# Edge pass of a graph layer: a tile's continued-row selection and the products of the visits' end values made by ScalarE instead of VectorE

## The chip, the cores and the metric

The kernel runs on one core of one Trainium2 chip. The metric is the device time of one execution, in microseconds. PE is TensorE, ACT is ScalarE, DVE is VectorE, POOL is GpSimd, SP is the engine that issues most DMAs.

## The reference

The layer adds three things to 6,250 rows of 256 values: a graph attention over 100,000 edges sorted by destination, a linear attention, and a mixture of eight experts. The part around the change is the graph attention, cut to what matters:

```
h_src = h[src]
h_dst = h[dst]
alpha = einsum(h_src, a_src) + einsum(h_dst, a_dst)
enc = relu(edge_attr @ edge_W.T + edge_b).reshape(-1, H, D)
alpha = alpha + sum(enc * h_dst, axis=-1)
alpha = where(alpha >= 0, alpha, 0.2 * alpha)
amax = segment_max(alpha, dst)
ex = exp(alpha - amax[dst])
denom = segment_sum(ex, dst)
out = segment_sum(h_src * (ex / denom[dst])[..., None], dst)
```

There are 8 heads (H) of 32 values (D). Divisions by the denominator come after the pass: the kernel sums `ex` beside each head's values, so a row has 8 x 33 = 264 values (ROW).

## The kernel before, in words

The program is a sequence of stages: tables for the edges, node rows, linear attention, the edge pass (`edge_pass`, from about 400 to about 1,610 us), the gate, and the experts. The change lies in `edge_pass` alone.

**Work.** The edges are cut into visits of 128 edges, two of which (a pair) belong to one tile of 128 destination nodes. A batch is 8 pairs or 16 visits (VB); there are 55 batches (NBATCH), numbered n. In a batch every engine walks four quarters q = 0 to 3, each with the pairs 2q and 2q+1. The batches overlap as a pipeline written out by hand: while the engines do the first part of batch n (`new`: encoding, fetching, multiplying, reducing to logits), they do the middle part of batch n-1 (`met`: running maxima and exponents) and the last part of batch n-2 (`old`: weighting and summing). The text of `batch(...)` of each engine fixes its order; an engine executes in that order, and waits on semaphores. Twelve batches are the body of a hardware loop (LONG), which is run four times (TURNS); a few batches stand before and behind it.

**First part.** PE multiplies edge attributes (`encode`, L860) into `ps_enc`; ACT makes `enc` of it with a Relu (`encoded`, L781); PE fetches the destinations' rows by a product with one-hot columns (`fetch`, L873) into `ps_hd`; DVE makes the one-hot columns (`one_hot`, L948), multiplies (`multiply`, L957) and reduces (`reduce`, L962). `ps_enc` is one buffer for two visits: `encode` of pair p waits until `encoded` of pair p-1 is done.

**Middle part.** PE turns the logits (`turn_logits`, L892). DVE makes two running maxima over each visit (`scans`, L1002 and L1004), the second into `best`. Then `visit_ends` (tile `ends`) is made: for each visit v and end e, `of_visit[:, v, e] * best[:, e * 127]` (L1006). PE spreads these among the visits (`meet_ends`, L897), DVE takes the maxima over visits in `across_visits` (L1011 to L1020) and writes `shifted`; ACT takes exponents (L805), PE turns them back (`turn_back`, L902 and L904) into `ps_ex`.

**Last part.** DVE multiplies gathered source rows with exponents (`weigh`, L970), PE sums them with one-hot rows (`collect`, L885) that ACT makes from distances (`distances`, L789, and `hot_rows`, L800), and DVE adds the sums to the accumulators (`accumulate`, L980). POOL issues the gathers of source rows (L756); each group of four waits for a `weigh`. Where the first visit of a batch continues a tile of the batch before, old sums fade: `first_rows` makes `row_sel`, a one-hot row matrix of the node at which the batch begins (L1024), ACT makes `fade_by_h` (L809 to L814), PE multiplies the two (`meet_fades`, L911), and DVE applies it (`fade_first`, L986).

Of the kernel before, what the change touches and what calls it, by code (L numbers as in the profile page):

```python
# [21 lines left out]
ALU = mybir.AluOpType  # L22
ACT = mybir.ActivationFunctionType
AX = mybir.AxisListType

P = 128
# [21 lines left out]
VB = 2 * PB  # L48
# [598 lines left out]
def edge_pass(nc, k):  # L647


    with ExitStack() as ctx:  # L650
        sb, ps, sem = allocators(nc, ctx)
# [15 lines left out]
        best = sb("best", [P, P])  # L667
        ends = sb("visit_ends", [P, VB, 2])
# [4 lines left out]
        rise = sb("rise", [P, 1])  # L673
        fade = sb("fade", [P, 1])
        row_sel = sb("row_sel", [P, P])
        fade_by_h = sb("fade_by_h", [P, H])
        ps_hd = ps("ps_hd", [P, 4, 512])
        ps_enc = ps("ps_enc", [P, 2, C])
# [13 lines left out]
        logits_step, logits_ready, turned, best_step, ends_ready, ends_met = (  # L692
            sem("logits_step"), sem("logits_ready"), sem("logits_turned"), sem("best_step"), sem("ends_ready"), sem("ends_met"))
        shifted_ready, rise_ready, exp_ready, fade_ready, ex_turned = (
            sem("shifted_ready"), sem("rise_ready"), sem("p_exp_ready"), sem("fade_ready"), sem("ex_turned"))
        sel_ready, fade_spread, fade_met, faded = sem("sel_ready"), sem("fade_spread"), sem("fade_met"), sem("faded")
        weighted_ready, away_ready, onehot_f_ready, summed, added = (
            sem("weighted_ready"), sem("away_ready"), sem("onehot_f_ready"), sem("summed"), sem("added"))
# [66 lines left out]
        @block.scalar  # L765
        def _(act):
            act.sem_inc(hd_done, 4)
            act.sem_inc(enc_taken, 1)
            act.sem_inc(prod_done, 2)
            act.sem_inc(reduced, 2)  # L770
            act.sem_inc(shifted_ready, 3)
            act.sem_inc(logits_ready, 3)
            act.sem_inc(faded, 1)
            act.sem_inc(weighted_ready, 12)
            act.sem_inc(summed, 4)

            def encoded(n, p):
                w = n * PB + p
                act.wait_ge(enc_done, w + 1)
                act.wait_ge(prod_done, w + 1)  # L780
                nc.scalar.activation(enc[:, p % 2].rearrange("p v (h d) -> p v h d", d=HW)[:, :, :, 0:D],  # L781
                                     ps_enc[:, :, :].rearrange("p v (h d) -> p v h d", d=D), ACT.Relu).then_inc(enc_taken, 1)

            def distances(n, q, pair):
                for b in range(2):
                    v = 2 * pair + b
                    if b == 0 and pair == 0:
                        act.wait_ge(onehot_f_ready, n * 4 + (q + 1))
                    nc.scalar.activation(away[:, v, :], k.iota_row[:, :], ACT.Abs, scale=-1.0,  # L789
                                         bias=k.local_col[:, bass.ds(n * VB + (4 * q + v), 1)]).then_inc(away_ready, 1)  # L790

            def sources(n, s):
                act.wait_ge(logits_ready, n + 1)
                nc.scalar.copy(src_idx[s][:, :], k.src_col[:, bass.ds(n * VB, VB)]).then_inc(idx_ready, 1)

            def hot_rows(n, q):
                act.wait_ge(away_ready, n * VB + (4 * q + 4))
                act.wait_ge(summed, n * PB + (2 * q + 2))
                a = 4 * (q % 2)
                nc.scalar.activation(onehot_f[:, a:a + 4, :], away[:, :, :], ACT.Relu, scale=-1.0, bias=1.0).then_inc(onehot_f_ready, 1)  # L800

            def exponents(m):
                act.wait_ge(shifted_ready, m + 4)
                act.wait_ge(ex_turned, m + 1)
                nc.scalar.activation(ex_t[:, :], shifted[:, :], ACT.Exp).then_inc(exp_ready, 1)  # L805

            def fades(m):
                act.wait_ge(weighted_ready, m * 4 + 12)
                nc.scalar.activation(rise[:, :], ps_ends[:, 1:2], ACT.Relu, scale=-1.0, bias=best[:, 0:1]).then_inc(rise_ready, 1)  # L809
                act.wait_ge(rise_ready, m + 1)  # L810
                nc.scalar.activation(fade[:, :], rise[:, :], ACT.Exp, scale=-1.0).then_inc(fade_ready, 1)
                act.wait_ge(fade_ready, m + 1)
                act.wait_ge(fade_met, m + 1)
                nc.scalar.activation(fade_by_h[:, :], k.ident[:, 0:H], ACT.Copy, scale=fade[:, 0:1]).then_inc(fade_spread, 1)  # L814

            def batch(n, j, new, met, old, ahead):
                for q in range(4):
                    for pair in range(2):
                        if new:
                            encoded(n, 2 * q + pair)  # L820
                        if ahead and q == 0 and pair == 0:
                            sources(n + 1, (j + 1) % 3)
                        if met and q == 3 and pair == 1:
                            exponents(n - 1)
                        if old and q < 3:
                            distances(n - 2, q + 1, pair)
                        if met and q == 3:
                            distances(n - 1, 0, pair)
                    if old and q < 3:
                        hot_rows(n - 2, q + 1)  # L830
                    if met and q == 3:
                        hot_rows(n - 1, 0)
                        fades(n - 1)

            act.sem_inc(ex_turned, 1)
            act.sem_inc(fade_met, 1)
            act.sem_inc(onehot_f_ready, 1)
            for s in range(3):
                sources(s, s)
            batch(0, 0, True, False, False, False)  # L840
            batch(1, 1, True, True, False, False)
            batch(2, 2, True, True, True, True)
            with act.Fori(0, TURNS) as it:
                for j in range(LONG):
                    batch(it * LONG + (3 + j), j % 3, True, True, True, True)
            for n in range(TAIL, NBATCH):
                batch(n, n % 3, True, True, True, n < NBATCH - 1)
            batch(NBATCH, NBATCH % 3, False, True, True, False)
            batch(NBATCH + 1, (NBATCH + 1) % 3, False, False, True, False)

        @block.tensor
        def _(pe):
# [39 lines left out]
                nc.tensor.transpose(ps_alpha[:, :], alpha[:, s].rearrange("p v h -> p (v h)"), k.ident[:, :]).then_inc(turned, 1)  # L892

            def meet_ends(m):
                pe.wait_ge(ends_ready, m + 1)
                pe.wait_ge(weighted_ready, m * 4 + 11)
                nc.tensor.matmul(ps_ends[:, 2:2 * VB + 2], k.same_h[:, :], ends[:, :, :].rearrange("p v t -> p (v t)"),  # L897
                                 start=True, stop=True).then_inc(ends_met, 1)
# [44 lines left out]
        def _(dve):  # L943
# [54 lines left out]
            def scans(m, s, turn):  # L998
                dve.wait_ge(turned, m + 1)
                dve.wait_ge(masks_in[s], turn * 16 + 16)  # L1000
                reset = masks[s][:, 2 * P:3 * P + 1]
                nc.vector.tensor_tensor_scan(fwd[:, :], reset[:, 0:P], ps_alpha[:, :], FAR, ALU.add, ALU.max).then_inc(best_step, 1)  # L1002
                dve.wait_ge(best_step, m * 6 + 1)
                nc.vector.tensor_tensor_scan(best[:, ::-1], reset[:, 1:P + 1][:, ::-1], fwd[:, ::-1], FAR, ALU.add, ALU.max).then_inc(best_step, 1)  # L1004
                dve.wait_ge(best_step, m * 6 + 2)
                nc.vector.tensor_tensor(ends[:, :, :], k.of_visit[:, :, :], best[:, 0:P:P - 1].unsqueeze(1).to_broadcast([P, VB, 2]),  # L1006
                                        ALU.mult).then_inc(ends_ready, 1)

            def across_visits(m, s):
                dve.wait_ge(ends_met, m + 1)  # L1010
# [7 lines left out]
                                                   ALU.add, ALU.max).then_inc(best_step, 1)  # L1018
                dve.wait_ge(best_step, m * 6 + 6)
                nc.vector.tensor_tensor(shifted[:, :], ps_alpha[:, :], best[:, :], ALU.subtract).then_inc(shifted_ready, 1)  # L1020

            def first_rows(m):
                dve.wait_ge(fade_met, m + 1)
                nc.vector.tensor_scalar(row_sel[:, :], k.iota_row[:, :], k.first_at[:, bass.ds(m, 1)], None, ALU.is_equal).then_inc(sel_ready, 1)  # L1024

            def batch(n, j, turn, new, met, old, older):
                s, s1, s2 = j, (j + 2) % 3, (j + 1) % 3
# [2 lines left out]
                for q in range(4):  # L1030
# [20 lines left out]
                    if met and q == 1:  # L1051
                        scans(n - 1, s1, turn if j > 0 else turn - 1)
                    if met and q == 2:
                        across_visits(n - 1, s1)
                    if met and q == 3:
                        first_rows(n - 1)
                    if new:
                        reduce(n, q, s)
                    if new and q == 3 and not (isinstance(n, int) and n == NBATCH - 1):
# [6 lines left out]
            dve.wait_ge(set_up, 3)  # L1066
            one_hot(0, 0)
            batch(0, 0, 0, True, False, False, False)
            batch(1, 1, 0, True, True, False, False)
            batch(2, 2, 0, True, True, True, False)  # L1070
# [1082 lines left out]
```

## Time and profile before

| | |
|---|---|
| median of 3 runs | 2607.03 us (2604.45 to 2614.2) |
| the profiled execution's own time | 2607.36 us |
| its span, first to last instruction | 2605.6 us |
| busy over the span | PE 80%, DVE 70%, PE weight loads 63%, POOL 48%, ACT 46% |
| `row_sel` on DVE (L1024) | 55 instructions, 282 ns each |
| `visit_ends` on DVE (L1006) | 55 instructions, 195 ns each |

The busy shares are means over the whole program. The edge pass is the stretch in which the 40 slices of the page show DVE at 8 to 9 tenths or more. In a list of instructions by time a row gives the start, the busy time, the engine, line and operation, and in brackets how long the engine sat idle before it and what ended that. Successive instructions of an engine can overlap: one can start before the end shown for the one ahead of it.

### The profile page before, as it was taken

The page shows a single profiled execution, that of the slowest core. Times are in us where ns is not written, and L with a number is a line of the kernel's source. Part 1 is how long each engine was busy: PE and PEld are TensorE (multiplying, and loading weights), DVE is VectorE, ACT ScalarE, POOL GpSimd, SP SyncE. Part 2 cuts the span into 40 slices and gives each one's busy share as a digit, 9 for nine tenths or more (in the row PEclk, how much of TensorE's full clock was granted, in tenths as well). Part 3 has the DMA queues.
Part 4 walks back from the last instruction along what each step waited for, and adds up shares of the span by engine and source line. Part 5 has one row for each costly group of instructions (what it writes and reads, how often), then busy time and mean ns, then how long its engine had stood idle before and what let it go on. Part 6 is the DMA issues. An engine that isn't in the chain of part 4 may idle for free. (4 is left out here: it accounts for less than half of the span.)

```text
span 2605.6 us, 54781 instructions
## 1 busy us (share of the span) xinstructions
PE 2082.6 (80%) x12614; PEld 1640.6 (63%) x12615; DVE 1834.3 (70%) x3976; ACT 1190.1 (46%) x3068; POOL 1257.6 (48%) x1412
## 2 busy tenths in 40 slices
PE   0397667777777778777877776878999999999994
PEld 0265435555555555555555554477989898989983
DVE  4688979999899989998999998772333333333331
ACT  0165615555555555555555554533333333333331
POOL 3022027777677766766677661052333343433331
PEclk9998889999999999999999998989999999999997
DMA  8234058777677767777778773744222222222224
GB/s 211 73 140 128 1 170 239 221 222 221 192 212 214 213 194 211 210 207 204 203 215 237 210 210 86 238 151 114 33 37 35 35 35 35 35 35 36 34 37 113
DMA packets 236040, 367.73 MB, mean 141 GB/s; under 512 B 48175, under 2 KB 183867, under 8 KB 235513
## 3 DMA queue, kind: packets, MB, share of 16 engines
q0 software_dynamic: 63232, 155.47, 25.4%
q1 hardware_dynamic: 164797, 200.65, 25.1%
q10 hardware_dynamic: 7788, 9.19, 1.2%
q8 instruction: 71, 1.16, 0.2%
q14 instruction: 152, 1.25, 0.2%
HBM read 316.04 MB, written 61.97 MB: 145 GB/s over the span
## 5 line engine op out<-in xcount | busy, mean ns | idle before, releaser
L756 POOL DMA_INDIRECT rows<-h_rows,row_idx x880 | 843.9, 959 | 352.9 <-issue 245.0
L885 PE MATMUL ps_sum<-weighted,onehot_f 128*128 128x264 f32 x1760 | 459.0, 404 | 199.6 <-DVE arena L980 169.0
L781 ACT ACTIVATE enc<-ps_enc 128x512 f32<-128x512 f32 x440 | 262.8, 597 | 521.9 <-PE ps_enc L860 515.5
L885 PEld LDWEIGHTS ps_sum<-weighted,onehot_f 128*128 128x128 f32 x1760 | 306.0, 193 | 297.8 <-ACT onehot_f L800 159.9
L1917 PE MATMUL e_ps_ht<-e_rows_t,w_now 128*128 128x128 f32 x3360 | 401.1, 278 | 0.0
L873 PE MATMUL ps_hd<-hd,onehot 128*128 128x264 bf16 x2640 | 377.8, 280 | 26.7 <-DVE onehot L948 18.7
L1917 PEld LDWEIGHTS e_ps_ht<-e_rows_t,w_now 128*128 128x128 f32 x3360 | 386.4, 193 | 5.6
L1881 POOL DMA_INDIRECT node_out<-e_out,node_row x105 | 177.6, 1691 | 434.5 <-ACT e_out L1961 320.7
L1927 PE MATMUL e_ps_y<-arena,hidden_t 128*128 x1680 | 379.9, 379 | 0.0
L1927 PEld LDWEIGHTS e_ps_y<-arena,hidden_t 128*128 128x128 f32 x1680 | 311.0, 190 | 39.3
L957 DVE TENSOR_TENSOR prod<-enc,ps_hd 128x528 f32<-128x528 f32 x440 | 306.7, 698 | 22.0 <-PE ps_hd L873 15.4
L873 PEld LDWEIGHTS ps_hd<-hd,onehot 128*128 128x128 bf16 x2640 | 258.1, 99 | 80.0 <-issue 27.9
L789 ACT ACTIVATE away<-iota_row,local_col 128x128 f32<-128x128 f32 x880 | 299.8, 391 | 0.2
L970 DVE TENSOR_TENSOR weighted<-rows,ps_misc 128x1056 f32<-128x1056 f32 x220 | 274.1, 1246 | 18.1 <-issue 10.4
L962 DVE TENSOR_REDUCE alpha<-prod 128x32 f32<-128x1056 f32 x220 | 274.0, 1246 | 0.1
L2024 DVE TENSOR_SCALAR hidden_t<-e_ps_ht,b_cols 128x128 f32<-128x128 f32 x420 | 118.3, 344 | 218.8 <-PE e_ps_ht L1917 218.8
L1961 ACT ACTIVATE e_out<-e_ps_y,row_weight 128x256 f32<-128x256 f32 x105 | 49.8, 474 | 400.0 <-PE e_ps_y L1927 400.0
L860 PE MATMUL ps_enc<-enc_w,ea_t 128*128 128x256 bf16 x880 | 173.1, 279 | 32.2 <-issue 16.7
L980 DVE TENSOR_TENSOR arena<-arena,ps_sum 128x264 f32 x440 | 186.0, 423 | 4.4 <-DVE arena L980 2.9
L2007 DVE TENSOR_SCALAR e_rows<-e_rows 128x256 f32<-128x256 f32 x106 | 43.7, 412 | 187.3 <-DMA e_rows<-x_rows,from_row_now 187.3
L2029 DVE COPY w_now<-w_t 128x1024 f32 x106 | 74.7, 705 | 134.7 <-issue 134.7
L1871 POOL DMA_INDIRECT e_rows<-x_rows,from_row_now x106 | 107.7, 1016 | 86.0 <-POOL from_row_now L1868 82.2
(370 smaller groups left out, 2560.9 us busy)
## 6 DMA issues: line engine op xcount, KB each, us to landing
hd<-hd_part_rows SPq DMA_DIRECT2D x440, 198.0 KB
loc_row<-local_rows SPq DMA_DIRECT2D x110, 256.0 KB
w_raw<-in_W SPq DMA_DIRECT2D x16, 1024.0 KB
rows<-h_rows,row_idx POOLq DMA_INDIRECT x880
hd_part_rows<-h_parts SPq DMA_DIRECT2D x49, 198.0 KB, 2.1
h_rows<-h_row SPq DMA_DIRECT2D x49, 136.0 KB, 1.7
base_rows<-base_ring SPq DMA_DIRECT2D x49, 128.0 KB, 1.7
g_base<-base_rows SPq DMA_DIRECT2D x7, 896.0 KB
```

Of the source, the lines that this page charges most:

```text
L756: pool.indirect_dma_start(rows[s][:, v, :], None, k.h_rows[:, :], bass.IndirectOffsetOnAxis(ap=src_idx[s][:, v:v + 1], axis=0)).then_inc(r ...
L781: nc.scalar.activation(enc[:, p % 2].rearrange("p v (h d) -> p v h d", d=HW)[:, :, :, 0:D], ps_enc[:, :, :].rearrange("p v (h d) -> p v h ...
L789: nc.scalar.activation(away[:, v, :], k.iota_row[:, :], ACT.Abs, scale=-1.0, bias=k.local_col[:, bass.ds(n * VB + (4 * q + v), 1)]).then_i ...
L873: last = nc.tensor.matmul(ps_hd[:, 2 * (p % 2) + v, 0:ROW], onehot[half][:, c:c + P], hd[p % 4][:, i * ROW:(i + 1) * ROW], start=i == 0, s ...
L885: last = nc.tensor.matmul(ps_sum[p % 2][:, 0:ROW], onehot_f[:, b, :], weighted[:, b, :], start=v == 0, stop=v == 1)
L957: nc.vector.tensor_tensor(prod[:, b:b + 2, :], enc[:, p % 2], ps_hd[:, 2 * (p % 2):2 * (p % 2) + 2, 0:ROW], ALU.mult).then_inc(prod_done, 1)
L962: nc.vector.tensor_reduce(alpha[:, s, 4 * q:4 * q + 4, :].rearrange("p v h -> p (v h)"), heads(prod[:, b:b + 4, :].rearrange("p v c -> p ( ...
L970: nc.vector.tensor_tensor(weighted[:, b:b + 4, :].rearrange("p v (h d) -> p v h d", d=HW), rows[s][:, 4 * q:4 * q + 4, 0:ROW].rearrange("p ...
L980: nc.vector.tensor_tensor(k.acc[:, at, :], k.acc[:, at, :], ps_sum[p % 2][:, 0:ROW], ALU.add).then_inc(added, 1)
L1881: pool.indirect_dma_start(k.node_out[:, :], bass.IndirectOffsetOnAxis(ap=node_row[s][:, 0:1], axis=0), out[s][:, :], None, compute_op=ALU. ...
L1917: last = nc.tensor.matmul(ps_ht[n][:, m * P:(m + 1) * P], w1[s][:, 2 * a + n, m * P:(m + 1) * P], rows_t[s][:, a * P:(a + 1) * P], start=a ...
L1927: last = nc.tensor.matmul(ps_y[s][:, 0:C], hidden_t[s][:, m, :], k.w2_t[:, bass.ds(e * 4 + m // 2, 1), (m % 2) * C:(m % 2 + 1) * C], start ...
```

## The change

- DVE no longer makes `visit_ends`. ACT makes it in `visit_ends(m)`, with two instructions of 16 values per partition instead of one of 32: a Copy with `best[:, 0]` or `best[:, 127]` as the scale. It stands in quarter 2, right behind `encoded` of the quarter's first pair. PE's `meet_ends` waits for both.
- DVE no longer makes `row_sel`. ACT makes it in `first_rows(m)`, with two instructions: the distance `abs(first_at - iota)` into a new tile `sel_gap`, and `relu(1 - distance)` into `row_sel`. It stands at the end of quarter 2, behind `hot_rows`; on DVE it stood in quarter 3.
- The values are the same: the distances are whole numbers.

```
+            def visit_ends(m):
+                act.wait_ge(best_step, m * 6 + 2)
+                act.wait_ge(ends_met, m)
+                for e in range(2):
+                    nc.scalar.activation(ends[:, :, e], k.of_visit[:, :, e], ACT.Copy, scale=best[:, e * (P - 1):e * (P - 1) + 1]).then_inc(ends_ready, 1)
+
+            def first_rows(m):
+                act.wait_ge(sel_ready, m)
+                nc.scalar.activation(sel_gap[:, :], k.iota_row[:, :], ACT.Abs, scale=-1.0, bias=k.first_at[:, bass.ds(m, 1)]).then_inc(gap_ready, 1)
+                act.wait_ge(gap_ready, m + 1)
+                act.wait_ge(fade_met, m + 1)
+                nc.scalar.activation(row_sel[:, :], sel_gap[:, :], ACT.Relu, scale=-1.0, bias=1.0).then_inc(sel_ready, 1)
...
@@ scalar, batch
+                        if met and q == 2 and pair == 0:
+                            visit_ends(n - 1)
...
+                    if met and q == 2:
+                        first_rows(n - 1)
...
@@ tensor, meet_ends
-                pe.wait_ge(ends_ready, m + 1)
+                pe.wait_ge(ends_ready, 2 * m + 2)
...
@@ vector, scans
-                dve.wait_ge(best_step, m * 6 + 2)
-                nc.vector.tensor_tensor(ends[:, :, :], k.of_visit[:, :, :], best[:, 0:P:P - 1].unsqueeze(1).to_broadcast([P, VB, 2]),
-                                        ALU.mult).then_inc(ends_ready, 1)
...
@@ vector
-            def first_rows(m):
-                dve.wait_ge(fade_met, m + 1)
-                nc.vector.tensor_scalar(row_sel[:, :], k.iota_row[:, :], k.first_at[:, bass.ds(m, 1)], None, ALU.is_equal).then_inc(sel_ready, 1)
...
@@ vector, batch
-                    if met and q == 3:
-                        first_rows(n - 1)
```

The order on the engines moves at two places. On ACT, in quarter 2 of a batch inside the loop, from `encoded` of the first pair to `encoded` of the second, before:

```order
L781 ACTIVATE enc<-ps_enc 128x16x32
L788 REGISTER_ALU
L789 ISA
L789 ACTIVATE away<-iota_row,local_col 128x128
L789 ISA
L789 ACTIVATE away<-iota_row,local_col 128x128
L779 REGISTER_ALU
L781 ACTIVATE enc<-ps_enc 128x16x32
```

and with the change, from the same instruction to the `encoded` that opens quarter 3:

```order
L783 ACTIVATE enc<-ps_enc 128x16x32
L805 ISA
L808 ACTIVATE visit_ends<-of_visit,best 128x16 x2
L790 REGISTER_ALU
```

```order
L799 REGISTER_ALU
L802 ACTIVATE onehot_f<-away 128x512
L812 ISA
L812 ACTIVATE sel_gap<-iota_row,first_at 128x128
L815 ACTIVATE row_sel<-sel_gap 128x128
L781 REGISTER_ALU
L783 ACTIVATE enc<-ps_enc 128x16x32
```

Two `visit_ends` products now stand ahead of the second pair's `enc`, and the two instructions for `row_sel` ahead of the next quarter's first. On DVE, behind the second scan in quarter 1, before:

```order
L1003 ISA
L1004 SCALAR_TENSOR_TENSOR best<-visit_masks,fwd 128x128
L1005 REGISTER_ALU
L1006 TENSOR_TENSOR visit_ends<-of_visit,best 128x32
L962 TENSOR_REDUCE alpha<-prod 128x32
```

and with the change:

```order
L1022 ISA
L1023 SCALAR_TENSOR_TENSOR best<-visit_masks,fwd 128x128
L981 TENSOR_REDUCE alpha<-prod 128x32
```

The reduction now follows the scan directly, with no wait for the scan's result between them.

## Rows read from the trace of the kernel before

**Rows 1.** The page: busy us (share of the span) of each engine.

```profile
PE 2082.6 (80%) x12614; PEld 1640.6 (63%) x12615; DVE 1834.3 (70%) x3976; ACT 1190.1 (46%) x3068; POOL 1257.6 (48%) x1412
```

**Rows 2.** Busy time by stretch: length, then PE, PEld, DVE, ACT, POOL, PEclk, DMA.

```profile
801.57:823.13 21.56, 17.05 (x105) 12.46 (x104) 21.20 (x39) 12.60 (x33) 15.34 (x17) 1.00 0.74 213
...
1116.70:1120.10 3.40, 3.40 (x8) 2.60 (x9) 2.45 (x5) 0.27 (x1) 2.66 (x3) 0.50 0.74 207
```

**Rows 3.** Waits of DVE, 420 to 1600 us: total us, times, longest.

```profile
DVE prod L957 <- PE ps_hd L873: 12.0, 7, 2.2
DVE weighted L970 <- issue: 10.4, 3, 3.7
DVE weighted L970 <- PE ps_misc L904: 7.5, 6, 1.5
```

**Rows 4.** Timeline, quarters 1 and 2 of one batch, DVE, ACT, PE and POOL.

```profile
817.24 0.43 DVE L1004 TENSOR_TENSOR_SCAN best<-visit_masks,fwd 128x128 f32<-128x128 bf16 x1
817.70 0.19 DVE L1006 TENSOR_TENSOR visit_ends<-of_visit,best 128x32 f32<-128x32 f32 x1
...
817.81 1.25 DVE L962 TENSOR_REDUCE alpha<-prod 128x32 f32<-128x1056 f32 x1
...
818.34 0.60 ACT L781 ACTIVATE enc<-ps_enc 128x512 f32<-128x512 f32 x1 [2.71 <-PE ps_enc L860]
818.83 0.68 ACT L789 ACTIVATE away<-iota_row,local_col 128x128 f32<-128x128 f32 x2
818.97 1.25 DVE L970 TENSOR_TENSOR weighted<-rows,ps_misc 128x1056 f32<-128x1056 f32 x1
...
819.42 0.60 ACT L781 ACTIVATE enc<-ps_enc 128x512 f32<-128x512 f32 x1
...
820.27 0.41 PE L897 MATMUL ps_misc<-visit_ends,same_h 128*128 128x32 f32 x2 [0.21 <-DVE weighted L970]
821.03 0.95 POOL L756 DMA_INDIRECT rows<-h_rows,row_idx  x1 [0.93 <-DVE weighted L970]
821.08 0.70 DVE L957 TENSOR_TENSOR prod<-enc,ps_hd 128x528 f32<-128x528 f32 x1
...
822.28 0.95 POOL L756 DMA_INDIRECT rows<-h_rows,row_idx  x1 [0.30 <-issue]
...
823.59 0.60 ACT L781 ACTIVATE enc<-ps_enc 128x512 f32<-128x512 f32 x1 [2.33 <-PE ps_enc L860]
```

**Rows 5.** Timeline, quarter 3 into quarter 0, DVE and PE.

```profile
806.20 0.28 DVE L1024 TENSOR_SCALAR row_sel<-iota_row,first_at 128x128 f32<-128x128 f32 x1
...
806.39 1.25 DVE L962 TENSOR_REDUCE alpha<-prod 128x32 f32<-128x1056 f32 x1
...
807.47 0.30 PE L904 MATMUL ps_misc<-ident,ex_t 128*128 128x128 f32 x1
...
807.56 0.48 DVE L948 TENSOR_SCALAR onehot<-loc_row,iota_col 128x1024 bf16<-128x1024 bf16 x1
...
807.95 1.25 DVE L970 TENSOR_TENSOR weighted<-rows,ps_misc 128x1056 f32<-128x1056 f32 x1
...
808.28 0.84 PE L873 MATMUL ps_hd<-hd,onehot 128*128 128x264 bf16 x6 [0.28 <-DVE onehot L948]
...
809.24 0.70 DVE L957 TENSOR_TENSOR prod<-enc,ps_hd 128x528 f32<-128x528 f32 x1
```

**Rows 6.** Groups by line: ACT's nearest instructions.

```profile
L789 ACT ACTIVATE away<-iota_row,local_col 128x128 f32<-128x128 f32 x880 | 299.8, 391 | 0.2
...
L805 ACT ACTIVATE ex_t<-shifted_sb 128x128 f32<-128x128 f32 x55 | 16.6, 302 | 1.8 <-DVE shifted_sb L1020 1.8
L814 ACT ACTIVATE fade_by_h<-ident,fade 128x8 f32<-128x8 f32 x55 | 16.6, 301 | 1.8
```

**Rows 7.** Timeline, PE and DVE just behind the second stretch of rows 2.

```profile
1120.27 0.30 PE L904 MATMUL ps_misc<-ident,ex_t 128*128 128x128 f32 x1
...
1120.61 1.25 DVE L970 TENSOR_TENSOR weighted<-rows,ps_misc 128x1056 f32<-128x1056 f32 x1 [1.47 <-PE ps_misc L904]
```

More of the change, by code:

```diff
@@ L675, in edge_pass @@
         row_sel = sb("row_sel", [P, P])
+        sel_gap = sb("sel_gap", [P, P])
         fade_by_h = sb("fade_by_h", [P, H])
@@ L695, in edge_pass @@
             sem("shifted_ready"), sem("rise_ready"), sem("p_exp_ready"), sem("fade_ready"), sem("ex_turned"))
+        gap_ready = sem("sel_gap_ready")
         sel_ready, fade_spread, fade_met, faded = sem("sel_ready"), sem("fade_spread"), sem("fade_met"), sem("faded")
```

## The prediction

> **What bounds the kernel now.** I read the busy shares first [rows 1]. No engine is full over the whole program, and TensorE has the largest share, so this view alone would say that work taken from DVE is worth nothing. The change touches one stage, so I read that stage: the stretch from 801.57 to 823.13 us is one batch of the edge pass, 21.56 us long, and in it DVE is busy 21.20 us, ACT 12.60, PE 17.05 [rows 2]. The list of DVE's waits says the same over 1,180 us: DVE waited 12.0 us for `ps_hd`, 10.4 us behind nothing that the profile shows, and 7.5 us for the exponents that PE turns back, and little else [rows 3]. So DVE's instruction stream sets the length of a batch, and a piece taken from it shortens the batch, until another engine comes last.
>
> **What an instruction of DVE costs in the batch.** Busy times are not the price, since instructions overlap. In the timeline the reduction starts at 817.81 with 1.25 us of busy time, and the independent product after it starts at 818.97, that is 0.09 us before the end shown [rows 4]. An instruction that waits for its predecessor's result starts after its end: the second scan runs 817.24 to 817.67, and `visit_ends` starts at 817.70 [rows 4]. I therefore price by starts.
>
> **Removed from DVE, term 1: visit_ends.** From the second scan's start to the reduction's start are 817.81 - 817.24 = 0.57 us [rows 4]. With the product and its wait gone, the reduction depends on nothing in the scan, and starts 0.09 us before the scan's end: 0.43 - 0.09 = 0.34. Saved: 0.23 us a batch. No row shows a reduction directly behind a scan. If nothing overlapped there, 0.43 would stand and 0.14 be saved; if the product's whole busy time counted with the wait, 0.22. I take 0.23, since the reduction is as independent as the pair in the rows; 0.14 is the low end.
>
> The Trainium skill ("VectorE: DVE Perf Modes", The DRAIN you can't avoid) says that the next instruction doesn't start until the pipeline is empty, and that a semaphore costs nothing extra. Taken so, this term would be 0.14 us and the whole gain about 5 us less. The rows above speak against it, as the start at 818.97 precedes an end at 819.06 and the waiting one at 817.70 doesn't.
>
> **Removed from DVE, term 2: row_sel.** It starts at 806.20 and the reduction behind it at 806.39 [rows 5]: 0.19 us a batch. The next two things on the path must keep up. `weigh` at 807.95 waits for L904, whose end is shown at 807.77, 0.18 us before [rows 5]; in a batch where DVE did wait for it, `weigh` (1120.61) followed that end (1120.57) by 0.04 us [rows 7]. So `weigh` can move forward by 0.14 us only, as the `collect` ahead of it on PE waits for an accumulation that stands ahead of `row_sel` on DVE, and doesn't move. But behind it `multiply` at 809.24 isn't released by `weigh`: that started at 807.95 and would free DVE at 807.95 + 1.25 - 0.09 = 809.11. It waits for PE's fetch, which starts at 808.28 behind the one-hot columns (807.56 to 808.04) and ends at 809.12 [rows 5]. These columns are DVE's and move by the full 0.19 us, so `multiply` does too, to 809.05, and `weigh` at 807.81 leaves DVE free at 808.97. I take 0.19 us; the low end is 0.14, if PE's own sequence holds the fetch as it would hold `weigh`.
>
> **Added to ACT, in quarter 2.** Two products of 16 values with a scale from memory. The nearest row is `fade_by_h` (8 values, same form), 301 ns [rows 6]; overlapped as ACT's others, 0.2 to 0.3 us each, so 0.4 to 0.6 us together. They are queued ahead of two distances and the second pair's `enc`. ACT is free for them at about 818.85, 1.2 us after the scan ended, so they don't wait for it. Who waits behind: `meet_ends` on PE started at 820.27, held by a `weigh` [rows 4], and the products are done by 819.5. The second pair's `enc` (819.42 to 820.02) becomes 0.5 us late, 820.5; the `multiply` that needs it started at 821.08 and now starts at 820.85. Cover left: 0.3 us. Cost nothing. If the cover went, each further 0.1 us on ACT would be 0.1 us of the batch.
>
> **Added to ACT, at the end of quarter 2.** The distance costs as L789, 391 ns, the Relu as a 128-value instruction without pointer, 302 ns, with a small wait between [rows 6]: 0.7 us. ACT idled 2.33 us before the next `enc` at 823.59 [rows 4]. The first edit takes 0.5 us of that, DVE's earlier release of PE 0.23 us, and this 0.7: 0.9 us are left. `row_sel` is needed only by `meet_fades` in the next batch's quarter 0. Cost nothing.
>
> **The others.** PE has the same matmuls, and one more increment to wait for. POOL's gathers are 1.25 us apart when nothing holds them, 16 in a batch: 20.0 us, while at 821.03 it waited 0.93 us for a `weigh` [rows 4]; a batch of 21.14 us still leaves it about 1 us. No DMA changes.
>
> **The sum.** A full batch becomes 21.56 - 0.23 - 0.19 = 21.14 us. Of 55 batches, 9 have a stall of DVE at `weigh`, right after `row_sel` (3 and 6 times [rows 3]); that stall ends on PE's side and swallows term 2. So 46 x 0.42 + 9 x 0.23 = 19.3 + 2.1 = 21.4 us; less 0.3 us for the last two batches, where DVE isn't full and the way over ACT lies open. 2607.36 - 21.1 = 2586.3 us against the profiled execution, which is 0.3 us above the median of the runs. I say **2586 us**, 0.8% faster.
>
> **The rivals.**
>
> A. *Less than the whole of the terms.* No overlap behind the scan, and PE holding the q3 part: 46 x (0.14 + 0.14) + 9 x 0.14 = 14.1 us, 2593 us. The one overlap that the rows show speaks for my reading; that `weigh` can give only 0.14 us, and DVE would then be ahead of PE's fetch by no more than 0.08 us (808.97 to 809.05), speaks for this. 0.14.
>
> B. *TensorE's clock takes it back.* In the stretch 1116.70 to 1120.10 the granted clock is 0.50, that is 1.2 in place of 2.4 GHz, with 8 matmuls busy 3.40 us; DVE then waits 1.47 us for L904 [rows 2, 7]. The fall came behind idle time of PE in quarter 3. Such waits are 6 now [rows 3]. Where the lower level falls in a batch will shift with the batch's length: with none left the gain is 21 + 7 = 28 us (2579), with six more 21 - 9 = 12 us (2595). Within 0.5% or near it: 0.12.
>
> C. *ACT comes late (slower).* The place is the second pair's `enc` in quarter 2, on which `multiply` waits. It ended at 820.02, and `multiply` would start at 820.85, so the change pays up to 0.8 us of added ACT time, against an estimate of 0.5. From 1.2 us on, all 0.42 us are eaten and the kernel is slower; at 1.5 us, three times `fade_by_h`'s busy time each, a batch is 0.28 us longer: 55 x 0.28 = 15 us, 2622 us. The Trainium skill ("ScalarE: Activation LUTs", Rules for kernel authors) says to use VectorE, not ScalarE, for Relu and products, which would forbid this change. In this trace ACT's four instructions take 1.3 us where DVE's two take 0.48, but on the engine that idles. 0.04, and 0.01 for other ways to be slower.
>
> The forecast itself: 0.69, from 2580 to 2590.
>
> **How the numbers follow.** About 0.5% (13 us) is what a measurement of this kernel can tell from no change. The forecast and most of A, whose 14 us are just beyond that bound, are faster: 0.69 + 0.11 = 0.80. The rest of A and B are within: 0.15. Slower: 0.05. The range has to take in A's low end and B on both sides: 2579 to 2596; above it lie C and the far part of B.
>
> **What the profile after would show.** The length of a full batch: 21.14 us; 21.2 to 21.3 speaks for A. From the second scan's start to the reduction's: 0.34 us if term 1 is right, 0.43 if not. `multiply` behind the quarter-0 `weigh`: still held by `ps_hd`, and 0.19 us earlier against the accumulation of quarter 3. No new entry among DVE's waits for `enc` L781 (by its new line); one of over 50 entries would be C. ACT's two products: 0.3 us each. The granted clock: waits of 1.5 us at `weigh`, six or so; many more would be B. A median above 2596 would make me wrong on the bound, below 2579 on the size.

## The result, and the profile after

The changed kernel takes 2602.10 us (median of 20 runs, 2591.59 to 2610.71); the kernel before, run beside it, 2609.68 us (20 runs, 2604.00 to 2620.16). The ratio is 0.9966, with a 95% interval of 0.9954 to 0.9979: faster by 0.34%, which is 8.9 us; the two medians are 7.6 us apart. The forecast was 2586 us, 21 us less than before, and its range ended at 2596.

The page and the stretches after (busy time of PE, PEld, DVE, ACT, POOL, then the granted clock), to be held against [rows 1] and [rows 2]:

```profile
PE 2094.8 (81%) x12614; PEld 1650.0 (64%) x12615; DVE 1815.6 (70%) x3866; ACT 1239.8 (48%) x3288; POOL 1248.3 (48%) x1412
```

```profile
796.97:818.08 21.11, 17.01 (x107) 12.44 (x105) 20.82 (x37) 13.47 (x37) 15.15 (x16) 1.00 0.76 216
664.10:667.50 3.40, 3.36 (x8) 2.67 (x9) 2.40 (x4) 0.24 (x1) 2.75 (x3) 0.50 0.81 229
```

A batch in which nothing stalls is 21.11 us long, 0.45 us less than before. So the local saving is there, in the batches that have this length. The two places where DVE lost an instruction, in the timeline after, answer to [rows 4] and [rows 5]:

```profile
790.94 0.42 DVE L1023 TENSOR_TENSOR_SCAN best<-visit_masks,fwd 128x128 f32<-128x128 bf16 x1
791.28 1.23 DVE L981 TENSOR_REDUCE alpha<-prod 128x32 f32<-128x1056 f32 x1
...
792.54 0.50 ACT L808 ACTIVATE visit_ends<-of_visit,best 128x16 f32<-128x16 f32 x2
...
793.52 0.58 ACT L783 ACTIVATE enc<-ps_enc 128x512 f32<-128x512 f32 x1
...
794.54 0.69 DVE L976 TENSOR_TENSOR prod<-enc,ps_hd 128x528 f32<-128x528 f32 x1
...
797.24 0.60 ACT L783 ACTIVATE enc<-ps_enc 128x512 f32<-128x512 f32 x1 [1.26 <-PE ps_enc L879]
```

From the scan's start to the reduction's are 0.34 us, as forecast. ACT's two products take 0.50 us, the second `enc` ends at 794.10, and `multiply` starts at 794.54, 0.44 us after it. In front of the next quarter ACT still idles 1.26 us.

```profile
802.67 0.31 PE L923 MATMUL ps_misc<-ident,ex_t 128*128 128x128 f32 x1
803.02 1.25 DVE L989 TENSOR_TENSOR weighted<-rows,ps_misc 128x1056 f32<-128x1056 f32 x1
...
803.28 0.84 PE L892 MATMUL ps_hd<-hd,onehot 128*128 128x264 bf16 x6
...
804.25 0.70 DVE L976 TENSOR_TENSOR prod<-enc,ps_hd 128x528 f32<-128x528 f32 x1
```

`weigh` now starts 0.04 us behind PE's L923: PE holds it. `multiply` still waits for the fetch only. From one second scan to the next is the length of a batch, and it isn't always 21.11 us:

```profile
790.94 0.42 DVE L1023 TENSOR_TENSOR_SCAN best<-visit_masks,fwd 128x128 f32<-128x128 bf16 x1
812.24 0.42 DVE L1023 TENSOR_TENSOR_SCAN best<-visit_masks,fwd 128x128 f32<-128x128 bf16 x1
833.35 0.42 DVE L1023 TENSOR_TENSOR_SCAN best<-visit_masks,fwd 128x128 f32<-128x128 bf16 x1
```

The first of these two batches is 21.30 us long, the second 21.11. Of the 52 distances between such scans, the first and the last left out, 40 lie within 0.05 us of the full length in the kernel before, and 16 in the changed one; 22 of the changed kernel's are 0.1 to 0.6 us longer.

The list of DVE's waits differs too, for nearly the same stretch as [rows 3] (total us, times, longest):

```profile
DVE weighted L989 <- issue: 20.3, 3, 7.1
DVE weighted L989 <- PE ps_misc L923: 14.0, 9, 2.1
DVE prod L976 <- PE ps_hd L892: 5.6, 8, 2.1
DVE arena L1005 <- issue: 1.9, 4, 0.5
```

Waits for the exponents turned back are 14.0 us where they were 7.5. The longer waits behind "issue", one at each turn of the loop, are no loss by themselves: in the batch with the first turn DVE waits 6.9 us at `weigh`, and before it waited 3.7 us there and 3.3 us for `ps_hd`. One wait for the exponents, on DVE and on PE:

```profile
664.52 0.42 DVE L999 TENSOR_TENSOR arena<-arena,ps_sum 128x264 f32 x1
...
668.15 1.25 DVE L989 TENSOR_TENSOR weighted<-rows,ps_misc 128x1056 f32<-128x1056 f32 x1 [1.65 <-PE ps_misc L923]
```

```profile
664.14 3.69 PE L904 MATMUL ps_sum<-weighted,onehot_f 128*128 128x264 f32 x8 [1.92 <-DVE arena L999]
667.66 0.28 PE L921 MATMUL ps_misc<-best,last_visit 128*128 128x1 f32 x2
```

The eight sums take 3.69 us; at the upper level they take 2.02. The granted clock of the stretch is 0.50, that is 1.2 GHz, and ahead of it PE had idled 1.92 us. Such idle time doesn't tell by itself where the clock falls. In the changed kernel (first line) 1.73 us of it stand ahead of eight sums at the upper level, in the kernel before (second line) ahead of eight at the lower one:

```profile
800.68 2.02 PE L904 MATMUL ps_sum<-weighted,onehot_f 128*128 128x264 f32 x8 [1.73 <-DVE arena L999]
1116.59 3.71 PE L885 MATMUL ps_sum<-weighted,onehot_f 128*128 128x264 f32 x8 [1.73 <-DVE arena L980]
```

Between 420 and 1570 us the profiled execution of before has 4 such falls outside the loop's turns, that of after 9. The former, with a granted clock of 0.964 over the program, lies near the top of its kernel's runs (0.952 to 0.965), so 4 may be few for it. The means over many executions point the same way: the granted clock is 0.9590 for the kernel before (26 runs; 0.9588 to 0.9596 in other groups of runs), 0.9555 for the changed one (20 runs), and these means are uncertain by 0.001 or less. Within the runs of one kernel, too, a lower clock goes with a longer time: the correlation of the two is -0.72 over the 20 runs of the changed kernel and -0.55 over the 26 of the kernel before (-1 would be a straight line).

### The profile page after: what moved, and what is told of

Same layout as the page of the kernel before. It is cut to its first block and busy times, and to the rows that moved or that the text cites. A ratio compares the mean times of both kernels' runs of the same rounds, so it can differ in the third digit from the quotient of the medians.

```text
span 2596.9 us, 55005 instructions
## 1 busy us (share of the span) xinstructions
PE 2094.8 (81%) x12614; PEld 1650.0 (64%) x12615; DVE 1815.6 (70%) x3866; ACT 1239.8 (48%) x3288; POOL 1248.3 (48%) x1412
## 5 line engine op out<-in xcount | busy, mean ns | idle before, releaser
L758 POOL DMA_INDIRECT rows<-h_rows,row_idx x880 | 834.2, 948 | 351.9 <-issue 264.4
L904 PE MATMUL ps_sum<-weighted,onehot_f 128*128 128x264 f32 x1760 | 469.7, 412 | 198.2 <-DVE arena L999 195.1
L904 PEld LDWEIGHTS ps_sum<-weighted,onehot_f 128*128 128x128 f32 x1760 | 312.2, 196 | 299.0 <-ACT onehot_f L802 132.5
```

The lines of the kernel that those rows point to most:

```text
L758: pool.indirect_dma_start(rows[s][:, v, :], None, k.h_rows[:, :], bass.IndirectOffsetOnAxis(ap=src_idx[s][:, v:v + 1], axis=0)).then_inc(r ...
L904: last = nc.tensor.matmul(ps_sum[p % 2][:, 0:ROW], onehot_f[:, b, :], weighted[:, b, :], start=v == 0, stop=v == 1)
```

## The experiments

Each ratio is to the kernel before as it ran beside the kernel of the row, with medians of 2606.54 us (e1 to e4), 2607.03 (e5 to e8), 2607.70 (e9 to e11) and 2609.06 (e12). It isn't exactly the ratio of the two medians. Kernels of different groups are best compared by their ratios. "Clock" is the mean granted clock over a kernel's runs. A full batch is one in which nothing stalls; its length is that of the undisturbed batches of the profile.

| kernel | median, us | ratio to before | 95% interval | clock | full batch, us |
|---|---|---|---|---|---|
| before | 2609.68 | | | 0.9590 | 21.56 |
| changed | 2602.10 | 0.9966 | 0.9954 to 0.9979 | 0.9555 | 21.11 |
| e1, ends alone | 2599.87 | 0.9963 | 0.9945 to 0.9981 | 0.9576 | 21.32 |
| e2, rows alone | 2608.43 | 1.0008 | 0.9993 to 1.0022 | 0.9557 | 21.37 |
| e3, changed, filler in q 3 | 2589.05 | 0.9931 | 0.9912 to 0.9949 | 0.9630 | 21.12 |
| e4, before, filler in q 3 | 2604.93 | 0.9993 | 0.9983 to 1.0003 | 0.9619 | 21.56 |
| e5, changed, 3 fillers | 2581.89 | 0.9910 | 0.9895 to 0.9925 | 0.9632 | 21.11 |
| e6, before, 3 fillers | 2601.10 | 0.9981 | 0.9971 to 0.9991 | 0.9651 | 21.55 |
| e7, e5 without ACT's part | 2584.07 | 0.9914 | 0.9900 to 0.9929 | 0.9632 | 21.11 |
| e8, e5, four more products | 2608.34 | 1.0004 | 0.9994 to 1.0014 | 0.9637 | 21.57 |
| e9, changed, DVE padded | 2614.22 | 1.0032 | 1.0018 to 1.0045 | 0.9582 | 21.64 |
| e10, before, DVE padded | 2631.54 | 1.0092 | 1.0072 to 1.0111 | 0.9597 | 21.98 |
| e11, e5, body of 24 batches | 2568.34 | 0.9859 | 0.9836 to 0.9881 | 0.9655 | 21.11 |
| e12, e6, body of 24 batches | 2594.79 | 0.9953 | 0.9937 to 0.9969 | 0.9655 | 21.56 |

**The parts alone.** e1 is the change without `first_rows` on ACT, e2 the change without `visit_ends` on ACT:

```
@@ e1: vector
+                    if met and q == 3:
+                        first_rows(n - 1)
@@ e2: vector, scans
+                dve.wait_ge(best_step, m * 6 + 2)
+                nc.vector.tensor_tensor(ends[:, :, :], k.of_visit[:, :, :], best[:, 0:P:P - 1].unsqueeze(1)..., ALU.mult).then_inc(ends_ready, 1)
```

> visit_ends on ACT, row_sel left on DVE. Theory (the terms are right, and TensorE's clock takes the gain back): a full batch without a stall is 21.56 - 0.23 = 21.33 us, `weigh` in quarter 0 isn't held by the exponents turned back, as `row_sel` still stands ahead of it; in the whole the gain is what 0.23 x 52 = 12 us leave after more or fewer stretches at 1.2 GHz than before, each some 1.6 us. Rival (ACT's products cost time by their place ahead of the second `enc`): the full batch is longer than 21.33 us, and waits for `enc` show on DVE.

> row_sel on ACT, visit_ends left on DVE. Theory: a full batch without a stall is 21.56 - 0.20 = 21.36 us, with the wait of 0.04 us behind the exponents at `weigh` and `multiply` 0.06 us less held; in the whole 10 us less or more by the number of stretches at 1.2 GHz. Rival (PE's own sequence holds quarter 3, as prediction's case A): 21.42 us.

Both full batches are what starts gave, 21.32 us and 21.37 us, so both terms are right by themselves. The times don't follow them. e1 keeps 7 (by medians) to 10 us (by the ratio) of its 12 us, as much as the whole change, and e2 nothing of its 10 us. Between 420 and 1570 us of e2's trace `weigh` waits for the exponents 11 times:

```profile
DVE weighted L987 <- PE ps_misc L921: 18.1, 11, 1.7
```

In the same stretch of the kernel before these waits were 4, of 5.8 us in all. The clock of e2 is the lowest but one in the table.

**The clock held up.** Fillers are fp32 products on PE whose result nobody uses, put where PE idles before `collect`, in columns of a bank that is free there. e3 and e4 have five in quarter 3; e5 and e6 have 3, 1 and 5 in quarters 1, 2 and 3, as shown here:

```
@@ tensor, batch
+                    if old and q > 0:
+                        for _ in range((0, 3, 1, 5)[q]):
+                            last = nc.tensor.matmul(ps_sum[1][:, 272:400], k.same_h[:, :], k.same_h[:, :], start=True, stop=True)
+                        last.then_inc(filled, 1)
@@ vector, accumulate
+                if p in (1, 3, 5):
+                    dve.wait_ge(filled, m * 3 + (p + 1) // 2)
```

> The changed kernel, and in quarter 3 five more fp32 products of 128 columns on PE in its idle 1.7 us ahead of `collect`, into free columns of a `ps_sum` bank; their result isn't used. Theory (idle time of PE in quarter 3 lets the clock fall, and a fall costs 1.6 us at `weigh`): the isolated stretches at 1.2 GHz, 9 in full batches, nearly vanish, the full batch stays 21.11 us, and the time falls by 9 x 1.65 = 15 us to some 2587 us. Rival (the stalls come from somewhere else and the clock only shows it, or the filler delays PE): no less than 2602 us.

> The kernel before with the same filler. Theory: its 4 isolated stretches at 1.2 GHz vanish, 6 us less, 2603 us; the difference to the changed kernel with filler is then 52 x 0.45 = 23 us less a few, 16 to 22 us. Rival (the change costs time by itself on top of the clock): the two kernels with filler differ by 8 us, as without.

> The changed kernel with fillers on PE in three quarters: 3 in quarter 1, 1 in quarter 2, 5 in quarter 3, each ahead of `collect`. Theory: the last isolated stretches at 1.2 GHz, which began in quarter 1, go too; 2 to 5 us less than with the filler in quarter 3 alone, 2584 to 2588 us. Rival (the fillers come in the way of PE): 2590 us or more.

> The kernel before with the same three fillers. Theory (with the clock held, only the two terms of DVE are left): 16 to 22 us above the changed kernel with them. Rival: 10 us or less above it.

More work on PE makes the changed kernel faster. By the ratios it is 9 us in e3 and 15 us in e5; the medians, which stem from different groups of runs, are 13 and 20 us apart. The waits of DVE in e5:

```profile
DVE weighted L994 <- issue: 17.0, 3, 6.2
DVE prod L981 <- PE ps_hd L893: 3.7, 4, 2.3
...
DVE weighted L994 <- PE ps_misc L924: 0.4, 1, 0.4
```

The waits of 1.65 us for the exponents are gone. The distance between before and after is 7.6 us plain, 15.9 us with the filler in quarter 3 (e4 to e3; 16 to 22 were expected), and 19.2 us with three (e6 to e5); by the ratios it is 8.9, 16 and 18.5 us. For e4 the theory expected 6 us less than before, and it came out 1.6 us less: in its profile no isolated fall is left, but two of the three falls behind the loop's turns last 10.2 us, where all three had lasted 6.8. The three batches with a turn are 26.4 us longer than full ones in e4 and 21.5 us in the kernel before, which takes 4.9 of the 6 us back.

**What ACT took over.** e7 is e5 without the four added ACT instructions in the loop's batches: their semaphores are counted, and the end products and the row selection keep an older batch's values. e8 puts four more products ahead of the two:

```
@@ e8: scalar, visit_ends
+                act.wait_ge(more_done, 4 * m)
+                for e in range(4):
+                    nc.scalar.activation(more[:, :, e], k.of_visit[:, :, e % 2], ACT.Copy, scale=best[...]).then_inc(more_done, 1)
```

> The changed kernel with three fillers, and ACT's four added instructions left out in the 48 batches of the loop (the end products and the row selection keep an older batch's values; only the semaphores are counted). Theory (what ACT took over costs nothing, its cover holds): within 2 us of the changed kernel with three fillers. Rival (ACT's added work costs what is missing from the forecast): 5 us or more below it.

> The changed kernel with three fillers, and four more products like those of the ends ahead of them on ACT (0.84 us more ahead of the second `enc` of quarter 2). Cover by the profile after: `enc` ends 572.53, `multiply` starts 572.97, 0.40 us. Theory (the cover is 0.4 us and beyond it each 0.1 us is paid): the full batch becomes 21.11 + 0.44 = 21.55 us, and the time is 20 to 24 us above the changed kernel with three fillers. Rival (DVE makes the late start good elsewhere in the batch): under 10 us above it.

Without ACT's added work the kernel is no faster: 2584.07 against 2581.89 us. With four more products, which take 0.80 us from their first start to that of the next product (594.10 to 594.90), the second `enc` comes 0.80 us later, the full batch is 0.46 us longer and the kernel 26 us slower. Quarter 2 of one batch of e8:

```profile
594.10 0.91 ACT L812 ACTIVATE more_ends<-of_visit,best 128x16 f32<-128x16 f32 x4
594.90 0.49 ACT L814 ACTIVATE visit_ends<-of_visit,best 128x16 f32<-128x16 f32 x2
...
595.88 0.58 ACT L786 ACTIVATE enc<-ps_enc 128x512 f32<-128x512 f32 x1
596.36 0.68 ACT L794 ACTIVATE away<-iota_row,local_col 128x128 f32<-128x128 f32 x2
596.56 0.70 DVE L986 TENSOR_TENSOR prod<-enc,ps_hd 128x528 f32<-128x528 f32 x1 [0.37 <-ACT enc L786]
```

and the same in sum:

```profile
DVE prod L986 <- ACT enc L786: 21.0, 52, 0.7
```

Here `multiply` does wait, and starts 0.10 us behind the end of `enc` (596.46). So of the 0.44 us between the two in the changed kernel 0.34 us are cover, and 0.80 - 0.34 = 0.46 us are what the batch lost. Case C of the prediction is a real mechanism with the price that it was given, and the change stays some 0.3 us short of it.

**Is it the batch's length?** e9 makes the two removed instructions again on DVE of the changed kernel, e10 makes them a second time in the kernel before, both into tiles that nobody reads:

```
@@ e9: vector, scans, and quarter 3
+                dve.wait_ge(best_step, m * 6 + 2)
+                dve.wait_ge(pad_done, 2 * m)
+                nc.vector.tensor_tensor(pad_ends[:, :, :], k.of_visit[:, :, :], best[...], ALU.mult).then_inc(pad_done, 1)
...
+                        pad_rows(n - 1)
```

> The changed kernel without fillers, and on DVE the two removed instructions again at their old places, writing tiles that nobody reads: DVE has the work of before, ACT has the added work too. Theory A (the length of a batch sets which stretches of PE the clock falls in): a full batch is 21.56 us again, the mean granted clock of the runs goes back from 0.9555 to about 0.959, isolated falls are 3 to 6, and the time is that of the kernel before, 2604 to 2610 us. Theory B (the change brings the falls by what it does to the order of ACT and PE): the clock stays at 0.9555, and the time is 5 us or more above the kernel before.

> The kernel before with both instructions made twice on DVE, the second time into tiles that nobody reads. Priced by starts: 0.11 + 0.20 = 0.31 us more, a full batch of 21.87 us. With the clock as before that is 52 x 0.31 = 16 us, 2623 us. If the length of a batch sets the falls, it may lie up to 10 us to either side of that, with the granted clock going the other way; by Theory B the clock stays at 0.959.

e9's batch is 21.64 us, not 21.56, as the scan and `pad_ends` now lie 0.55 us apart where it was 0.46:

```profile
799.28 0.42 DVE L1026 TENSOR_TENSOR_SCAN best<-visit_masks,fwd 128x128 f32<-128x128 bf16 x1
799.83 0.19 DVE L1029 TENSOR_TENSOR pad_ends<-of_visit,best 128x32 f32<-128x32 f32 x1
799.94 1.25 DVE L984 TENSOR_REDUCE alpha<-prod 128x32 f32<-128x1056 f32 x1
```

That is 52 x 0.09 = 4.7 of the 6.5 us by which it is slower than the kernel beside it (2607.70). Its clock is 0.9582, near that of before, although ACT has all the added work, and `weigh` waits 4 times for the exponents, as before. This speaks for theory A and against ACT's work or order as what lets the clock fall, but it doesn't settle it: the time is 5 us or more above that of the kernel before, as theory B had it, and the profile shows 8 isolated falls where A expected 3 to 6, half of them where they hold up `ps_hd` and not `weigh`. That profiled execution had a clock of 0.954, well below the mean of its kernel. e10's batch is 21.98 us (21.87 expected), and 52 x 0.42 = 22 us of its 24 us are that; its clock is 0.9597. Over the six lengths without fillers the clock is 0.9555 at 21.11, 0.9576 at 21.32, 0.9557 at 21.37, 0.9590 at 21.56, 0.9582 at 21.64 and 0.9597 at 21.98. The three shorter batches have lower clocks than the three longer ones. Within each three the differences are no larger than the scatter of the means (0.0006 to 0.0014 each) allows, so no finer rule can be read from them.

**The loop's turns.**

```
-LONG = 12
+LONG = 24
```

> The changed kernel with three fillers, and a loop body of 24 batches run twice in place of 12 run four times, so that the loop turns back once and not three times. If the stalls of 6 to 7 us that stand at 690, 949 and 1209 us belong to the turns, two of them go, 12 to 14 us less: 2568 to 2571 us. If they belong to something else that comes every 12 batches, the time stays at 2582 us.

> The kernel before with three fillers and the loop body of 24 batches. With the clock held and only one turn of the loop, little but the two terms is left between it and the changed kernel in the same dress (2568 us): 52 x 0.44 = 23 us less 1 to 2 us at the one turn and 1 to 3 us of small stalls, 18 to 22 us, so 2586 to 2590 us. If the changed kernel had further costs of its own, the two would lie closer than 15 us.

e11 is 13.6 us faster than e5, and of three stalls of DVE at `weigh` one is left:

```profile
DVE weighted L994 <- issue: 5.3, 1, 5.3
```

The stalls belong to the turns. At 2568.34 us it beats both kernels, by 1.4% the one before. Against e6, e12 gains 6.3 us by the same edit, or 7 us by the ratios, so a turn is cheaper there. e11 and e12 belong to different groups of runs. By their ratios to the kernel before, 0.9859 and 0.9953, the change is worth 0.94%, 24.5 us, and by the medians 26.5 us; each ratio is uncertain by 4 to 6 us, and e11 ran only 4 times. 18 to 22 were expected, 52 x 0.45 = 23 us are the two terms. In the two profiled executions, 29.9 us apart, the stretch from the edge pass's first second scan to its last accounts for 20.6 us. The rest lies outside the edge pass, where the kernels are the same.

## Why the prediction was wrong

*DVE sets the batch:* right. What was taken from DVE's stream or added to it, priced by starts, moved the full batch by as much, in both directions (e1, e2, e9; in e10 0.42 us for 0.31).

*Term 1, 0.23 us:* right, 0.34 us from start to start. The reduction starts at 791.28, ahead of the scan's end at 791.36; with a wait for the scan's result in between the next instruction came 0.46 us after the scan's start, and with two waits 0.55. By the Trainium skill ("VectorE: DVE Perf Modes", The DRAIN you can't avoid) the next instruction waits until the pipeline is empty, but one that isn't held starts earlier. The prediction set only the first half against its rows; the second half agrees with the trace. That a semaphore costs nothing extra, as the same section measured it, doesn't agree with these three distances.

*Term 2, 0.19 us:* right. PE holds `weigh`, and `multiply` gets the whole nevertheless. Together the terms measured 0.45 us where 0.42 were forecast.

*ACT's cover:* right. It was put at 0.3 us, and e8 gives 0.34; e7 shows that the work costs nothing. (In case C, three times `fade_by_h`'s 0.30 us for each product would be 1.8 us and not 1.5, which changes nothing here.) The Trainium skill's rule to use VectorE for Relu and products ("ScalarE: Activation LUTs", Rules for kernel authors) prices the instruction: 0.50 us on ACT for the ends, 0.19 on DVE. Which engine the batch waits for decides here, and e8 shows from where on the rule would have been the better guide.

*The sum:* this is the step that failed. It reads "Of 55 batches, 9 have a stall of DVE at `weigh`", keeps these stalls at their number and their 1.5 us, as if they belonged to the program, and lets each of the other 46 batches gain the whole 0.42 us. Neither held. The lengths of the 52 batches between second scans, in the two profiled executions, add up like this:

| us | before | changed | difference |
|---|---|---|---|
| 52 full batches | 1121.1 | 1097.7 | -23.4 |
| behind isolated falls of the clock | 6.3 (4 batches) | 15.2 (9) | +8.9 |
| the three batches with a turn, above a full one | 21.5 | 22.4 | +0.9 |
| one batch in which PE waits for the DMA of `hd` | 1.7 | 2.4 | +0.7 |
| short stalls in the others | 1.0 (44 batches) | 5.1 (39) | +4.1 |
| sum | 1151.5 | 1142.7 | -8.8 |

The largest part is TensorE's clock. The stalls of DVE at `weigh` depend on it, and how often it falls changed with the change. The mechanism stood there as case B, with the right place and nearly the right price (1.65 us a fall for 1.5), but with 0.12 as its chance and 2595 us as its far end. The clock's mean went from 0.9590 to 0.9555. As the lower level is half the clock, the time at 1.2 GHz grew by 2 x 0.0035 x 2600 = 18 us in 2600, or 5.3 stretches of 3.4 us, and at 1.65 us each 9 us, as in the table. The fillers show that these falls cost the time: they raise the gain from 7.6 to 19.2 us, by 11.6 of the 13.5 us that are missing from the forecast's 21.1, or by the ratios from 8.9 to 18.5. They aren't a pure measure of it, as they move the other rows as well: with three fillers the turns are 14.9 us above full batches in the kernel before (e6) and 18.2 in the changed one (e5), and the short stalls 3.6 and 5.1 us.

The second part, 4 us, is the short stalls. They are 0.1 to 0.6 us each. In the changed kernel neither the fillers nor ACT's work change their sum: e5 and e7 have them in the same 20 batches, 5.1 us in all. Most recur 12 batches later, in each turn of the loop (24 batches later in e11), so they go with places in the loop's text. Among them are four of 0.4 us ahead of L1005 that the profile puts down to "issue". What they wait for stays open.

At the turns most of the saved time is lost as well: a batch with a turn takes 28.6 to 28.8 us before and 28.2 to 28.8 us after. With one turn in place of three (e11, e12) the distance between the kernels is 21 us (the edge pass of the profiled executions) to 27 us (the medians), that of the terms (23 us) within the noise.

What also stays open: why the changed kernel, and e2 with it, meets more falls than the one before. That PE idles ahead of `collect` where they strike, and that filling this time takes most of them away, is shown. That the batch's length shifts where they strike is argued: the clocks of e9 and e10 fit it, the 8 isolated falls in e9's profile and the 7 in e10's don't. The profiles of one execution each vary too much to count falls by.

## What to carry to other kernels

A stall that goes with a granted clock below 1.00 was no constant of this program: when a change alters a period, reprice every such stall from none to several times its number, and let the range say so. Don't multiply the gain of one clean round by the number of rounds: after a change, count how many rounds have the clean length (16 of 52 here, 40 before). Where the bound engine isn't PE and PE idles a little in each round, time the change once with the idle filled; that shows what it is worth, and the filler may be worth more than the change, as here. Price a removed instruction by the distance of starts, with its wait, and moved work by the cover at the one instruction queued behind it.

## What the runs showed of the hardware that was not expected

- Useless work on PE made the kernel faster, though PE is the busiest engine of the program. The fillers of e5 are 990 records of 0.28 us, in idle time, and it is 15 us (by the ratios) to 20 us (by the medians) faster than the changed kernel. The row, with count, busy us, mean ns and idle time before:

```profile
L947 PE MATMUL ps_sum<-same_h 128*128 128x128 f32 x990 | 142.0, 280 | 0.0
```

- The row selection's part alone (e2) lowered the mean clock too, from 0.9590 to 0.9557; for the ends alone (e1) 0.9576 isn't clear of the scatter. The part that saved 0.19 us in each of 52 batches left the kernel no faster (1.0008, 0.9993 to 1.0022).
- A turn of the hardware loop costs 3 to 7 us here: two turns less saved 13.6 us in the changed kernel with fillers (e5 to e11) and 6.3 us in the kernel before with them (e6 to e12). In the profiles the batch with a turn is 3.8 to 7.7 us longer than a full one in these two and the two kernels without fillers.
- A second wait on a semaphore, long fulfilled, added 0.09 us between two instructions of DVE (0.46 to 0.55 us from start to start).
